# Start of a two-layer graph attention kernel: the k weights' load moved ahead of one bias row and two masks

## The chip, the cores and the metric

The kernel runs on the 8 cores of one Trainium2 chip. Every core runs the same program on its own 8 of the 64 graphs, and nothing passes between cores. The metric is device time in microseconds of the slowest core. Engines are named as in the profile: PE (TensorE matmul), PEld (its weight load), DVE (VectorE), ACT (ScalarE), POOL (GpSimd) and SP (SyncE), which issues every load here.

## The reference

For each graph of 128 rows and 512 columns, h = relu(layernorm(x)), and x plus the following is returned (8 heads of 64, all in float32):

```python
eq, nk, nv = lin(h, q), lin(h, k), lin(h, v)          # "q", "k", "v" below
edge = ln(attn(eq, nk, nv, adj.T) + h, norm1)
nq = lin(h, e2n_q)                                    # "q2"
ek, ev = lin(edge, e2n_k), lin(edge, e2n_v)           # "ek", "ev"
node = ln(h + attn(nq, ek, ev, adj), norm2)
out = ln(node + lin(gelu(lin(node, w1)), w2), norm3)
```

`lin` is x @ w.T + bias with 512 x 512 weights for the first six (w1 and w2 are 512 x 2048 and back); `attn` masks scores where the adjacency is not positive.

## The kernel before

A core treats its graphs in two groups of four. Products keep float32 accuracy by splitting each operand into a high part (rounded to the matmul format) and a low part (the remainder); a product of 512-deep rows is then 12 matmuls: four pieces of the depth, three pairs of parts each.

**Staging of the weights.** The six weights come in the order v, q, k, q2, ek, ev (`W_ORDER`). Each is loaded whole, 1 MB, into one of three staging buffers in turn: v and q2 into the one that the profile shows as part of `proj_q` (its name is `proj_q2`; the profile drops trailing digits), q and ek into `proj_ek`, k and ev into `val_ev`. In the same way the load of the q2 weights reads `proj_q<-in_w_q` and its high part `w_q_hi<-proj_q`, while the load of the q weights reads `proj_ek<-in_w_q`. ACT makes the high parts of q, k and q2 (`split_hi`, four instructions each), DVE and POOL the low parts (`split_lo`).

**The queue of loads.** SP issues loads in the order of its program, all to one queue: four rows of x, four pieces of the v weights, the q weights, `col` (column biases, 12 KB), the two bias rows `bias_v` and `bias_ev` (each repeated to 128 partitions, 256 KB written), two masks of 256 KB each (`in_adj_by_edge`, `in_adj_by_node`, moved in pieces of 128 floats, 512 bytes), then the k weights. The loads of q2, ek and ev follow, each behind a wait until DVE or POOL is done with the buffer's former content.

**The first tiles.** PE computes the first nine output tiles in the order of `FIRST_TILES`: v of graph 0, four tiles of q, four of k, 12 matmuls each, all at line 1003. Two banks take turns, so tile n waits until tile n - 2 was taken out of its bank (`evac`). Tile 0 is taken out by DVE, which adds `bias_v`; tiles 1 to 8 by ACT, which adds a column of `col`. ACT's program is fixed:

```python
            act.wait_ge(s_const, 48)
            for n in range(len(FIRST_TILES)):
                evac(n)
                if n in (1, 4):
                    for k in range(KT):
                        split_hi(2 if n == 1 else 3, k)
```

so the four splits of the k weights stand behind the evacuation of tile 1 and ahead of that of tile 2, and the four of q2 stand between those of tiles 4 and 5. After the nine tiles come the scores (line 1042) and, written out in `attention_steps`, the units of attention with the other tiles between them. DVE adds the mask to the scores after POOL has turned the adjacency into 0 and -1e30 (`make_mask`). The ev tiles, the only use of `bias_ev`, come after the first eight units.

**The semaphore `s_const`** counts 16 for each of `col`, `bias_v` and `bias_ev`. ACT waits for 48 ahead of all evacuations, DVE ahead of that of tile 0.

Of the kernel before, what the change touches and what calls it, by code (L numbers as in the profile page):

```python
# [30 lines left out]
P = 128  # L31
# [298 lines left out]
def wait_alone(eng, sem, value):  # L330

    if value > 0:
        eng.wait_ge(sem, value)
        eng.nop(nofuse=True)


def build(nc, x, adj_by_layer, w, cols, bias_rows, n2, w1, w2, ffn_cols, ffn_rows, out):
# [10 lines left out]
    with ctx:  # L348
        def sb(name, shape, dt=F32, scope=ctx):
            return scope.enter_context(nc.sbuf_tensor(name, shape, dt))  # L350

        def sem(name):
            return ctx.enter_context(nc.semaphore(name))
# [22 lines left out]
        with ExitStack() as scope:  # L376
# [5 lines left out]
            bias_row = {k: sb(f"bias_{k}", [P, D], F32, scope) for k in ("v", "ev")}  # L382
# [55 lines left out]


        s_const, s_ident0, s_ident, s_ones = sem("s_const"), sem("s_ident0"), sem("s_ident"), sem("s_ones")  # L440
        s_first = [sem(f"s_first{k}") for k in range(KT)]
        s_stage = [sem(f"s_stage{i}") for i in range(3)]
        s_hi, s_lo = {who: sem(f"s_hi_{who}") for who in HI_BY}, {who: sem(f"s_lo_{who}") for who in LO_BY}
# [39 lines left out]
        def wait_lo(eng, i, k):  # L483

            for who, pieces in LO_BY.items():
                if (i, k) in pieces:
                    eng.wait_ge(s_lo[who], pieces.index((i, k)) + 1)
# [13 lines left out]
        @block.sync  # L501
        def _(sp):

            for b in range(GB):
                dst, landed = (x_row, s_xin) if b < 2 else (h_row, s_xfirst)
                sp.dma_start(dst[b % 2][:, :], x_v[0, b]).then_inc(landed[b % 2], 16)
            for i, kind in enumerate(W_ORDER):
                if i >= 3:
                    for k in range(KT):
                        wait_lo(sp, i - 3, k)  # L510
                pieces = w[kind].rearrange("(k p) n -> p k n", p=P)
                if i == 0:
                    for k in range(KT):
                        sp.dma_start(stage_of[kind][:, k, :], pieces[:, k, :]).then_inc(s_first[k], 16)
                else:
                    sp.dma_start(stage_of[kind], pieces).then_inc(s_stage[i % 3], 16)
                if i == 1:
                    sp.dma_start(col[:, :, :], cols).then_inc(s_const, 16)
                    for kk, src in zip(("v", "ev"), bias_rows):
                        sp.dma_start(bias_row[kk][:, :], src.partition_broadcast(P)).then_inc(s_const, 16)  # L520
                    for layer in range(2):
                        sp.dma_start(mask[layer][:, :, :], adj_v[layer][0]).then_inc(s_adj[layer], 16)
            sp.wait_ge(s_turn[("h", 0)], GB)
            sp.dma_start(h_row[0][:, :], x_v[0, 0]).then_inc(s_hin[0], 16)

            for step in steps:
                if step[0] == "load_x":
                    b = step[1]

                    wait_alone(sp, s_turn[("h", b // 2)], GB if b < 2 else b - 1)  # L530
                    sp.dma_start(x_row[b % 2][:, :], x_v[1, b]).then_inc(s_xin[b % 2], 16)
                elif step[0] == "load_h":
                    run, b = step[1:]

                    wait_alone(sp, s_add, LAYER_UNITS * run + 2 * b - 2)
                    sp.dma_start(h_row[b % 2][:, :], x_v[run // 2, b]).then_inc(s_hin[b % 2], 16)
                elif step[0] == "load_adj":
                    g, layer = divmod(step[1], 2)
                    wait_alone(sp, s_masked, (layer + 1) * LAYER_UNITS)
                    sp.dma_start(mask[layer][:, :, :], adj_v[layer][g]).then_inc(s_adj[layer], 16)  # L540
                elif step[0] == "apply" and step[1] == 1:
                    b = step[2]
                    wait_alone(sp, s_apply, GB + b + 1)
                    sp.dma_start(n2_v[0, b], row[b][:, :]).then_inc(s_n2out[b], 16)
                elif step[0] == "load_early":
                    wait_alone(sp, s_scores, UNITS + LAYER_UNITS)
                    sp.dma_start(ffn_col[:, :, :], ffn_cols[0]).then_inc(s_ffn_col, 16)
                    sp.dma_start(bias_up[:, :], ffn_cols[1]).then_inc(s_ffn_col, 16)
                    for b in range(GB):
                        wait_alone(sp, s_n2out[b], 16)  # L550
                        sp.dma_start(n_row[0][b], n2_v[0, b]).then_inc(s_n2in[b], 16)
                elif step[0] == "prep_load" and step[1] < PREPS:
                    i = step[1]
                    if i < 2:
                        wait_alone(sp, s_turn[("h", 1)], 3 + i)
                    else:
                        wait_alone(sp, s_prep_lo, i - 1)
                    sp.dma_start(x_row[i % 2][:, :], prep_src[i]).then_inc(s_prep_in[i % 2], 16)
                elif step[0] == "load_rows":
                    wait_alone(sp, s_act, 5)  # L560
                    wait_alone(sp, s_prep_lo, PREPS)
                    wait_alone(sp, s_apply, GROUPS * 2 * GB)
                    for dst, src in zip((gain2, shift2, bias_down, gain3, shift3[:, :]), ffn_rows):
                        sp.dma_start(dst, src.partition_broadcast(P)).then_inc(s_rows, 16)
                elif step[0] == "load_res":
                    g, b = step[1:]
                    if g == 0:
                        wait_alone(sp, s_act, EARLY_UPS)
                        wait_alone(sp, s_shift2, 1)
                    else:  # L570
                        wait_alone(sp, s_out, b + 1)
                    sp.dma_start(x_res[b], x_v[g, b]).then_inc(s_res_in[b], 16)
                elif step[0] == "out":
                    g, b = step[1:]
                    if (g, b) in SHARED_OUTS:
                        wait_alone(sp, s_out_shared, b + 1)
                    else:
                        wait_alone(sp, s_out, g * GB + b + 1 - g * len(SHARED_OUTS))
                    sp.dma_start(out_v[g, b], n_row[g][b]).then_inc(s_store[b], 16)
            for b in range(GB):  # L580
                sp.wait_ge(s_store[b], 16 * GROUPS)
# [99 lines left out]
        def _(act):  # L681
# [56 lines left out]
            keep()  # L738
            for k in range(KT):
                split_hi(1, k)  # L740
            act.wait_ge(s_const, 48)
            for n in range(len(FIRST_TILES)):
                evac(n)
                if n in (1, 4):
# [3 lines left out]
            for step in steps:  # L748
# [3 lines left out]
                elif step[0] == "h_again":  # L752

                    run, b = step[1:]
# [12 lines left out]
                elif step[0] == "apply":  # L767
                    run, b = step[1:]
# [10 lines left out]
                elif step[0] == "prep_hi":  # L779
                    i = step[1]  # L780
# [19 lines left out]
                elif step[0] == "out" and step[1:] in SHARED_OUTS:  # L800
                    g, b = step[1:]
# [6 lines left out]
        def _(dve):  # L808
# [36 lines left out]
            def evac(n):  # L845
                kind, _, b = TILES[n]
                if kind not in ("v", "ev"):
                    return
                dve.wait_ge(s_tile, n + 1)
                dst = (val_v if kind == "v" else val_ev)[:, b, :, 0:HD]  # L850
                nc.vector.tensor_tensor(dst, ps_tile[n % 2][:, :].rearrange("p (h d) -> p h d", h=H),
                                        bias_row[kind][:, :].rearrange("p (h d) -> p h d", h=H),
                                        ALU.add).then_inc(s_evac[n % 2], 1)
# [12 lines left out]
            for i, k in LO_BY["dve"][KT:]:  # L866
                split_lo(i, k)
                if (i, k) == (1, 1):
                    dve.wait_ge(s_const, 48)
                    evac(TILE_NO[("v", 0, 0)])  # L870

            for step in steps:
                if step[0] == "shift":

                    unit = step[1]
                    layer, v = divmod(unit % UNITS, LAYER_UNITS)
                    src = ps_scores[unit % 2][:, :].rearrange("p (j k) -> p j k", j=HU)
# [12 lines left out]
                elif step[0] == "norm":  # L890

                    unit = step[1]
                    run, b, par = unit // LAYER_UNITS, (unit % LAYER_UNITS) // 2, unit % 2
                    src = ps_av[par][:, 0:HU * HV].rearrange("p (j d) -> p j d", d=HV)
# [14 lines left out]
                elif step[0] == "ln_row":  # L909
                    run, b = step[1:]  # L910
                    dve.wait_ge(s_add, run * LAYER_UNITS + 2 * b + 2)
                    stats(run * GB + b, row[b][:, :], st_row[:, b, :], mv_row[:, b, :], s_bn_row, s_mv_row)
                elif step[0] == "ln_x":
                    b = step[1]
# [3 lines left out]
                elif step[0] == "prep_lo":  # L918
                    i = step[1]
# [11 lines left out]
                elif step[0] == "add_res":  # L931
                    g, b = step[1:]
# [3 lines left out]
                elif step[0] == "stats":  # L936
                    g, b = step[1:]
# [4 lines left out]
                elif step[0] == "moments":  # L942
                    g, b = step[1:]
# [5 lines left out]
                elif step[0] == "centre":  # L949

                    g, b = step[1:]
# [6 lines left out]
                elif step[0] == "out" and step[1:] not in SHARED_OUTS:  # L958
                    g, b = step[1:]
# [204 lines left out]
```

## Time and profile before

| | |
|---|---|
| Time, median of 3 runs (lowest, highest) | 420.78 us (419.88, 423.66) |
| Span of the profiled execution, slowest core (core 7) | 416.6 us |
| Spans of the 8 cores | 409.8 to 416.6 us |
| PE busy on core 7 | 396.8 us, 95% |
| DVE, ACT, POOL busy | 58%, 41%, 30% |

The page gives the profiled execution's span, from the first to the last instruction of a core; the device time of that same execution is not given beside it. The median of the runs is 4.2 us above the span. Times in the trace count from the start of a core's span.

### The profile page before, as it was taken

Reading aid. Unit: us, or ns where it says so; the run is one execution under the profiler, and the core shown is the slowest. Engines: PE = TensorE matmul, PEld = TensorE weight load, DVE = VectorE, ACT = ScalarE, POOL = GpSimd, SP = SyncE. Lnnn points to the kernel's source line nnn. Section 1 sums busy time; section 2 is a strip of 40 time slices with the busy share of each in tenths; the row PEclk is TensorE's granted clock in tenths of the full one; section 3 lists DMA queues with packets and bytes.
Section 4 is the critical chain, followed back from the end, with each engine's and each line's share of the span. In section 5 each row is a group of like instructions: output and inputs, shape, how many; then the busy total and the mean of one; then the engine's idle time right before and its main releaser. Section 6 shows DMA issues by size and latency. Waiting matters only on the chain.

```text
span 416.6 us, 5808 instructions; the slowest of 8 cores (409.8 to 416.6 us)
## 1 busy us (share of the span) xinstructions
PE 396.8 (95%) x2104; PEld 330.1 (79%) x2104; DVE 242.9 (58%) x417; ACT 172.1 (41%) x306; POOL 124.8 (30%) x169
## 2 busy tenths in 40 slices
PE   6879997999999999999999999999999999999993
PEld 5658886887888888887878888788888888888872
DVE  4622477744356669985556876763882756522166
ACT  3433464755344555775635765532330111111010
POOL 4510287332022324322001234002960128900015
PEclk9698998999999999999999999999999999999998
DMA  7986001130001323443101432334200013000002
GB/s 205 228 270 205 0 2 36 42 101 2 0 2 50 102 78 106 123 108 121 52 26 56 124 101 76 102 77 131 96 2 0 26 52 126 2 0 0 2 0 101
DMA packets 18315, 30.54 MB, mean 73 GB/s; under 512 B 2032, under 2 KB 4080, under 8 KB 18288
## 3 DMA queue, kind: packets, MB, share of 16 engines
q1 hardware_dynamic: 18288, 30.18, 24.4%
q8 instruction: 17, 0.28, 0.3%
q14 instruction: 10, 0.08, 0.1%
HBM read 27.03 MB, written 3.15 MB: 72 GB/s over the span
## 4 chain that ended last, share of the span: by engine, by line
PE 78%; DVE 5%; DMA 5%; POOL 4%; ACT 3%; SPq 2%; issue 2%; POOLq 0%; DVEq 0%
PE bank L1003 45%; PE bank L1012 20%; PE bank L1064 5%; DMA val_ev<-in_w_k 4%; PE bank L1042 4%; PE bank L1051 3%; PE bank L972 2%; DVE prob L888 1%; ACT row L770 1%; DVE peak L886 1%; DMA x_row<-in_ffn_w 1%; DVE prob L883 1%; POOL ln_row L602 1%; POOL w_ev_lo L613 1%; ACT w_k_hi L713 1%
## 5 line engine op out<-in xcount | busy, mean ns | idle before, releaser
L644 POOL TENSOR_TENSOR row<-row,h_row 128x256 f32<-128x256 f32 x32 | 23.9, 746 | 97.4 <-DVE row L902 97.3
L797 ACT ACTIVATE proj_k<-bank,bias_up 128x512 f32<-128x512 f32 x24 | 16.5, 689 | 80.9 <-PE bank L1003 80.9
L1003 PE MATMUL bank<-hT_hi,w_q_hi 128*128 128x512 f32 x96 | 40.0, 416 | 2.8 <-ACT proj_q L727 2.8
L928 DVE CAST act_hi<-proj_k 128x512 fp32r<-128x512 f32 x24 | 16.7, 695 | 37.8 <-PE bank L1012 37.4
L1003 PE MATMUL bank<-hT_hi,w_q_lo 128*128 128x512 f32 x96 | 38.2, 398 | 0.0
L1003 PE MATMUL bank<-hT_lo,w_q_hi 128*128 128x512 f32 x96 | 37.9, 395 | 0.0
L762 ACT ACTIVATE prob<-prob 128x512 f32<-128x512 f32 x32 | 20.1, 629 | 33.5 <-DVE prob L888 33.5
L883 DVE TENSOR_TENSOR prob<-bank,mask 128x512 f32<-128x512 f32 x32 | 21.9, 684 | 12.3 <-PE bank L1042 12.3
L751 ACT ACTIVATE probT<-bank 128x512 f32<-128x512 f32 x32 | 19.1, 596 | 21.8 <-PE bank L1051 21.8
L670 POOL TENSOR_SCALAR var_out<-mv_out 128x1 f32<-128x1 f32 x8 | 5.1, 634 | 73.6 <-DVE mv_out L948 73.6
L888 DVE TENSOR_TENSOR prob<-prob,peak 128x512 f32<-128x512 f32 x32 | 23.6, 738 | 1.1
L1003 PEld LDWEIGHTS bank<-hT_hi,w_q_hi 128*128 128x128 f32 x96 | 18.2, 189 | 6.5 <-ACT proj_q L727 3.3
L930 DVE TENSOR_TENSOR act_lo<-proj_k,act_hi 128x512 fp32r<-128x512 f32 x24 | 22.4, 934 | 0.8
L1051 PE MATMUL bank<-ident,prob 128*128 128x128 f32 x128 | 20.2, 280 | 2.8 <-ACT prob L762 2.7
L886 DVE TENSOR_REDUCE peak<-prob 128x4 f32<-128x512 f32 x32 | 22.0, 686 | 1.1
L1003 PEld LDWEIGHTS bank<-hT_hi,w_q_lo 128*128 128x128 f32 x96 | 18.3, 191 | 4.2
L896 DVE RECIPROCAL recip<-bank 128x4 f32<-128x4 f32 x32 | 5.5, 173 | 26.9 <-PE bank L1064 24.1
L1003 PEld LDWEIGHTS bank<-hT_lo,w_q_hi 128*128 128x128 f32 x96 | 18.4, 192 | 3.3
L1003 PE MATMUL bank<-hT_hi,w_k_hi 128*128 128x512 f32 x48 | 19.6, 409 | 0.0
L1003 PE MATMUL bank<-hT_lo,w_k_hi 128*128 128x512 f32 x48 | 18.9, 393 | 0.0
L1051 PEld LDWEIGHTS bank<-ident,prob 128*128 128x128 f32 x128 | 14.3, 144 | 5.8 <-ACT prob L762 3.7
L1003 PE MATMUL bank<-hT_hi,w_k_lo 128*128 128x512 f32 x48 | 18.8, 391 | 0.0
(192 smaller groups left out, 1072.3 us busy)
## 6 DMA issues: line engine op xcount, KB each, us to landing
x_row<-in_ffn_w SPq DMA_DIRECT2D x32, 256.0 KB, 2.7
h_row<-in_x SPq DMA_DIRECT2D x18, 256.0 KB, 2.6
val_v<-in_x SPq DMA_DIRECT2D x8, 256.0 KB, 3.4
x_row<-in_x SPq DMA_DIRECT2D x6, 256.0 KB, 4.0
proj_q<-in_w_v SPq DMA_DIRECT2D x4, 256.0 KB, 6.7
proj_ek<-in_w_q SPq DMA_DIRECT2D x1, 1024.0 KB, 11.1
val_ev<-in_w_k SPq DMA_DIRECT2D x1, 1024.0 KB, 17.3
proj_q<-in_w_q SPq DMA_DIRECT2D x1, 1024.0 KB, 14.7
```

Source lines behind the costliest of these rows:

```text
L644: nc.gpsimd.tensor_tensor(dst, dst, parity_heads(h_row[b % 2][:, :], par), ALU.add).then_inc(s_add, 1)
L751: nc.scalar.activation(probT[:, :], ps_probT[:, :], ACT.Copy).then_inc(s_pt_evac, 1)
L762: nc.scalar.activation(prob[unit % 2][:, :], prob[unit % 2][:, :], ACT.Exp, scale=SCALE).then_inc(s_exp, 1)
L883: nc.vector.tensor_tensor(dst, src, mask[layer][:, v // 2, :].unsqueeze(1).broadcast_to([P, HU, P]), ALU.add).then_inc(s_masked, 1)
L886: nc.vector.tensor_reduce(peak[:, unit % 2, :], dst, AX.X, ALU.max).then_inc(s_peak, 1)
L888: nc.vector.tensor_tensor(dst, dst, peak[:, unit % 2, :].unsqueeze(2).broadcast_to([P, HU, P]), ALU.subtract).then_inc(s_shift, 1)
L928: nc.vector.tensor_copy(hi, act_f(f)).then_inc(s_act_hi, 1)
L930: nc.vector.tensor_tensor(lo, act_f(f), hi.bitcast(F32), ALU.subtract).then_inc(s_act, 1)
L1003: last = nc.tensor.matmul(ps_tile[n % 2][:, :], lhsT, rhs, start=(k == 0 and i == 0), stop=(k == KT - 1 and i == 2))
L1012: mm = nc.tensor.matmul(ps_down[b][:, :], a[:, b * P:(b + 1) * P], c[t], start=(start and i == 0), stop=(stop and i == 2))
L1051: last = nc.tensor.transpose(ps_probT[:, j * P:(j + 1) * P], prob[unit % 2][:, j * P:(j + 1) * P], ident[:, :])
L1064: last = nc.tensor.matmul(ps_av[par][:, j * HV:(j + 1) * HV], probT[:, j * P:(j + 1) * P], (val_ev if layer else val_v)[:, b, 2 * j + par, ...
```

## The change

On SP the load of the k weights moves up behind that of `bias_v`; `bias_ev` and the two masks follow it. No load is added, dropped or changed. `bias_ev` gets a semaphore of its own, for which DVE waits once, ahead of the first ev tile's evacuation, and the two waits on `s_const` ask for 32 (`col` and `bias_v`) in place of 48.

```diff
+        s_bias_ev = sem("s_bias_ev")
...
                 if i == 1:
                     sp.dma_start(col[:, :, :], cols).then_inc(s_const, 16)
-                    for kk, src in zip(("v", "ev"), bias_rows):
-                        sp.dma_start(bias_row[kk][:, :], src.partition_broadcast(P)).then_inc(s_const, 16)
+                    sp.dma_start(bias_row["v"][:, :], bias_rows[0].partition_broadcast(P)).then_inc(s_const, 16)
+                elif i == 2:
+                    sp.dma_start(bias_row["ev"][:, :], bias_rows[1].partition_broadcast(P)).then_inc(s_bias_ev, 16)
                     for layer in range(2):
                         sp.dma_start(mask[layer][:, :, :], adj_v[layer][0]).then_inc(s_adj[layer], 16)
...
-            act.wait_ge(s_const, 48)
+            act.wait_ge(s_const, 32)
...
                 dve.wait_ge(s_tile, n + 1)
+                if (kind, b) == ("ev", 0):
+                    dve.wait_ge(s_bias_ev, 16)
...
-                    dve.wait_ge(s_const, 48)
+                    dve.wait_ge(s_const, 32)
                     evac(TILE_NO[("v", 0, 0)])
```

SP's loads from the q weights to those of q2, before; a row is a load, destination and source:

```order
L516 DMA proj_ek<-in_w_q 128x4x512
L518 DMA col<-in_cols 128x24
L520 DMA bias_v<-in_n2e_v_b 128x512
L520 DMA bias_ev<-in_e2n_v_b 128x512
L522 DMA mask<-in_adj_by_edge 128x4x128
L522 DMA mask<-in_adj_by_node 128x4x128
L516 DMA val_ev<-in_w_k 128x4x512
L516 DMA proj_q<-in_w_q 128x4x512
```

The same stretch of SP now:

```order
L517 DMA proj_ek<-in_w_q 128x4x512
L519 DMA col<-in_cols 128x24
L520 DMA bias_v<-in_n2e_v_b 128x512
L517 DMA val_ev<-in_w_k 128x4x512
L522 DMA bias_ev<-in_e2n_v_b 128x512
L524 DMA mask<-in_adj_by_edge 128x4x128
L524 DMA mask<-in_adj_by_node 128x4x128
L517 DMA proj_q<-in_w_q 128x4x512
```

The k weights (`val_ev<-in_w_k`) passed three loads; the q2 weights (last row) keep their place behind all of them.

On ACT, which evacuates the tiles that PE waits for, the first tiles now read as follows; `[waits ...]` names the semaphores, `s_stage2` that of the k weights and `s_stage0` that of the q2 weights:

```order
L729 ACTIVATE proj_q<-bank,col 128x512 [waits s_tile,s_const]
L715 ACTIVATE w_k_hi<-val_ev 128x512 [waits s_stage2] x4
L729 ACTIVATE proj_q<-bank,col 128x512 [waits s_tile] x3
L715 ACTIVATE w_q_hi<-proj_q 128x512 [waits s_stage0] x4
L729 ACTIVATE proj_k<-bank,col 128x512 [waits s_tile] x4
```

Before, these rows stand in the same order (lines 727 and 713); none moved, and only the count that the first waits for changed.

On DVE the evacuations of the ev tiles, with the wait that is new:

```order
L830 CAST eT_hi<-proj_ek 128x4x128 [waits s_turned_edge0]
L832 TENSOR_TENSOR eT_lo<-proj_ek,eT_hi 128x4x128 [waits s_turn_hi_edge0]
L855 TENSOR_TENSOR val_ev<-bank,bias_ev 128x8x64 [waits s_bias_ev,s_tile]
L855 TENSOR_TENSOR val_ev<-bank,bias_ev 128x8x64 [waits s_tile]
L830 CAST eT_hi<-proj_ek 128x4x128 [waits s_turned_edge0]
```

Before, the same five stand there, both evacuations waiting for `s_tile` alone.

## Rows read from the trace of the kernel before

**Rows 1.** Spans and granted PE clock of all cores.

```profile
core 0: 411.0 us, clock 0.985
core 1: 416.5 us, clock 0.979
core 2: 409.8 us, clock 0.987
core 3: 414.1 us, clock 0.988
core 4: 416.5 us, clock 0.984
core 5: 413.3 us, clock 0.983
core 6: 410.9 us, clock 0.987
core 7: 416.6 us, clock 0.980
```

**Rows 2.** Chain that ended last, core 7: start us, us, what.

```profile
9.60 17.30 DMA val_ev<-in_w_k
26.90 0.02 issue
26.93 2.19 ACT w_k_hi L713 x4
```

**Rows 3.** Timeline of PE, core 7: start, us, work, [idle before <- releaser].

```profile
18.55 0.39 PE L1003 MATMUL bank<-hT_hi,w_q_hi 128*128 128x512 f32 x1
...
29.74 0.50 PE L1003 MATMUL bank<-hT_hi,w_q_hi 128*128 128x512 f32 x1 [2.84 <-ACT proj_q L727]
...
45.20 1.56 PE L1042 MATMUL bank<-proj_k,proj_q 64*128 64x128 f32 x16
```

**Rows 4.** Timeline of ACT, core 7: evacuation of tile 1.

```profile
21.57 0.69 ACT L727 ACTIVATE proj_q<-bank,col 128x512 f32<-128x512 f32 x1 [3.75 <-PE bank L1003]
```

**Rows 5.** Stretches, core 7: busy PE PEld DVE ACT POOL, PEclk, DMA, GB/s.

```profile
32.00:34.00 2.00, 2.00 (x6) 1.52 (x6) 0.00 (x0) 0.00 (x0) 0.00 (x0) 0.50 0.76 83
```

**Rows 6.** Timeline of PE, core 2: first q matmul, first scores.

```profile
17.84 0.40 PE L1003 MATMUL bank<-hT_hi,w_q_hi 128*128 128x512 f32 x1
...
39.70 1.56 PE L1042 MATMUL bank<-proj_k,proj_q 64*128 64x128 f32 x16
```

**Rows 7.** Timeline of PE, core 4: first q matmul, two gaps, first scores.

```profile
18.11 0.40 PE L1003 MATMUL bank<-hT_hi,w_q_hi 128*128 128x512 f32 x1
...
22.27 0.50 PE L1003 MATMUL bank<-hT_hi,w_q_hi 128*128 128x512 f32 x1 [1.25 <-DVE val_v L851]
...
31.06 0.79 PE L1003 MATMUL bank<-hT_hi,w_q_hi 128*128 128x512 f32 x1 [3.05 <-ACT proj_q L727]
...
46.45 1.56 PE L1042 MATMUL bank<-proj_k,proj_q 64*128 64x128 f32 x16
```

**Rows 8.** Timeline of SP, core 7: start of a load's issue, us it took.

```profile
6.40 0.78 SPq L520 DMA_DIRECT2D bias_v<-in_n2e_v_b  x1
...
9.60 3.20 SPq L516 DMA_DIRECT2D val_ev<-in_w_k  x1
...
15.24 0.94 SPq L516 DMA_DIRECT2D proj_q<-in_w_q  x1
```

**Rows 9.** Loads, core 7, first 45 us: KB each, us from issue to landing.

```profile
proj_q<-in_w_q SPq DMA_DIRECT2D x1, 1024.0 KB, 14.7
...
val_ev<-in_w_ev SPq DMA_DIRECT2D x1, 1024.0 KB, 7.7
bias_v<-in_n2e_v_b SPq DMA_DIRECT2D x1, 256.0 KB, 9.9
```

**Rows 10.** Timeline of DVE, core 7: evacuation of tile 0.

```profile
19.65 0.69 DVE L851 TENSOR_TENSOR val_v<-bank,bias_v 128x512 f32<-128x512 f32 x1 [2.07 <-DMA bias_ev<-in_e2n_v_b]
```

**Rows 11.** Timeline of POOL, core 7: the first mask.

```profile
22.89 1.95 POOL L594 TENSOR_SCALAR mask<-mask 128x512 f32<-128x512 f32 x1 [2.91 <-DMA mask<-in_adj_by_edge]
```

**Rows 12.** Tile bias_ev, core 7: ns min/median/max, first and last start us.

```profile
L851 DVE TENSOR_TENSOR val_ev<-bank,bias_ev x8: 677/691/692, 90.5 to 212.8; 128x512 f32<-128x512 f32 x8
```

## The prediction

> **What bounds the kernel now.** I read the spans of the cores first. Three cores need 410 to 411 us, two 413 to 414, three 416.5 [rows 1]. The program is the same everywhere and the metric is the slowest, so the question is what the slow three have that the fast three have not. Then I followed the chain of waits of core 7: its early part rests on the load of the k weights, issued at 9.60 and landed at 26.90, and on the four splits of them by ACT behind it [rows 2]. PE's timeline shows what that costs. PE starts the q tiles at 18.55, runs three of them, and stands idle 2.84 us until 29.74, released by ACT's evacuation of a q tile [rows 3]. It is not the k weights themselves that PE lacks there: ACT has taken out tile 1 by 21.57 + 0.69 = 22.26 [rows 4], then waits in its program for the k weights, and the evacuation of tile 2, whose bank PE needs for the fourth q tile, is queued behind their splits. After the gap the granted clock is 0.50 in the stretch 32 to 34 us, the lower of its two levels, 1.2 GHz [rows 5]; no work explains that but the gap ahead of it.
>
> A fast core prices both effects together. On core 2, from the first q matmul to the first scores, the same 96 matmuls take 39.70 - 17.84 = 21.86 us [rows 6]; on core 7 they take 45.20 - 18.55 = 26.65 [rows 3]. The difference, 4.79 us, is 2.84 of gap and 1.95 of slow clock and small change. Core 4 has two gaps, 1.25 behind DVE's evacuation of tile 0 and 3.05 of the kind of core 7; there the stretch takes 46.45 - 18.11 = 28.34, 6.48 more than on core 2 [rows 7].
>
> What follows the first scores is nearly the same on all: 416.6 - 45.20 = 371.4 on core 7, 370.0 on core 4, 370.1 on core 2 [rows 1, 3, 6, 7]. So time won before the scores reaches the end, provided that nothing later is tied to the clock on the wall.
>
> **The change part by part.** *The k weights pass three loads (bias_ev, two masks, 768 KB).* They will stand directly behind bias_v, which landed at 6.40 + 9.9 = 16.3 [rows 8, 9]. When do they land? The trace shows no such order, so I bound it. At best they take what the next megabyte took: the q2 weights landed at 15.24 + 14.7 = 29.94, 3.04 behind the k weights, which gives 16.3 + 3.0 = 19.3 [rows 2, 8, 9]. At worst they save only the bytes at that quick rate: 768 KB are 0.75 x 3.04 = 2.3 us, and 26.90 - 2.3 = 24.6. Between the two lies the mean pace of the whole stretch: 1.75 MB in 26.90 - 16.3 = 10.6 us is 6.1 us for one, landing at 22.4. I take 22.4, as it is the pace of the very stretch into which the load moves; both ends stay for the range.
>
> How early is enough? From landing to PE's restart it took 29.74 - 26.90 = 2.84 us (splits, evacuation, release) [rows 2, 3], and PE ran out of work at 29.74 - 2.84 = 26.90. So a landing by 24.06 leaves no gap, and one before 22.26 wins nothing more, since ACT is at tile 1 until then [rows 4]. At 22.4 the gap on core 7 is 0; at 24.6 it is 0.5. Without a gap I expect no slow clock, as on core 2. Core 7 wins 4.79.
>
> *The waits for 32 in place of 48.* DVE waited for bias_ev until 19.65 to evacuate tile 0 [rows 10]; it will go on once the tile is there. On core 7 this frees nothing for PE, whose second q tile needs that bank about 12 matmuls after 18.55, at 18.55 + 12 x 21.86 / 96 = 21.3, later than 19.65 + 0.69. On core 4 it takes away the 1.25 us gap [rows 7], so that core 4 wins up to 6.48.
>
> *What moves behind.* The three loads that are passed will be complete when the k weights were before, at 26.90 on core 7, as the bytes ahead of that point are the same. The first mask is then ready by 26.90 + 1.95 = 28.9 at the latest, where POOL began it at 22.89 [rows 11]; DVE wants it behind the scores, at 40.4 and later, so 11 us cover it. Nothing else waits on POOL there. The new wait of DVE for bias_ev stands at 90.5 us [rows 12], over 60 us after the landing; DVE's queue behind it waits for nothing. Both cost 0. SP's issues are the same in number; that of the k weights held SP for 3.20 us, to 12.80, and SP was to issue the q2 weights only at 15.24 [rows 8]. If the three short issues are held instead, 2.4 us cover that, and behind it the queue itself, which is full until 26.90.
>
> *What is late next.* With the gap gone PE reaches the third k tile, which needs the evacuation of the first, at 18.55 + 72 x 21.86 / 96 = 34.9. ACT takes that out behind the splits of q2, so by the same 2.84 the q2 weights must land by 32.1. They land at 29.94 on core 7 [rows 8, 9], and all bytes ahead of them are the same. 2.2 us cover it, less on a core whose queue is slower.
>
> **The sum.** Core 7: 416.6 - 4.8 = 411.8. Core 4: 416.5 - 6.5 = 410.0. Core 1, at 416.5, I take as core 7: 411.7. Cores 0, 2 and 6 have little to win and stay at 411.0, 409.8 and 410.9; cores 3 and 5 fall to about 411 [rows 1]. Slowest 411.8: 4.8 us less. Against the profiled execution's span of 416.6, with the 4.2 us between it and the median unchanged, the time is 420.78 - 4.8 = 416.0.
>
> **The rivals.** *The masks cost only their bytes.* Then the k weights land 2.3 us earlier and no more. Core 7 would be nearly healed, core 4 not: its gaps come to 3.05 + 1.25 - 2.3 = 2.0 us, and if the slow clock stays with them it wins 2.3 only: 416.5 - 2.3 = 414.2 and 418.4 in the measure; without the slow clock some 416.5. Taken as 417.8. For it: the quick megabyte. Against it: 1.75 MB took 10.6 us where the quick pace would make 5.3, so this stretch holds something dearer than bytes. The Trainium skill (DMA: Bandwidth & Descriptors, Specifications) puts the smallest transfer at line rate at 512 bytes, which is the size of a mask's piece; by that rule the masks cost bytes alone and this rival is the forecast, 417.8, while the pace of the stretch on core 7 speaks against it.
>
> *The slow spell belongs to the time, not to the loads.* All eight cores load at once; if whatever slows the queue between 16 and 23 us strikes whoever is in it, the k weights take 10 us from 16.3 and land at 26.3. Core 7 wins 0.6, and the time is 420.2. For it: cores with the same program differ by 7 us at the scores. Against it: what is queued less by 768 KB should come out sooner at any pace.
>
> *A new wait behind the q2 weights.* On cores where they land after 32.1 (by core 7's clock) PE stands at the third k tile. A miss of 1 us gives back 1: 417.0; with the slow clock as well, 419.
>
> *Slower.* SP could be held behind a full queue by bias_ev and the masks, as it was 3.20 us at the k weights, and so issue the q2 weights late. From issue to landing a load that finds little ahead of it took 7.7, that of the ev weights [rows 9]. Issued at 26.9, they land at 34.6: a gap of 2.5 and 1.95 of slow clock, and the gain is gone. That is the point from which it decides; issued at 30 they land at 37.7, a gap of 5.6, with the clock 7.5 against 4.8 won: 423.5. Against it: 2.4 us of SP's time are free, and 12 more are hidden in the queue.
>
> **How the numbers follow.** 1% of 420.78 is 4.2 us, so the bound for faster by over 1%, about what a measurement can tell, is 416.6, right above my 416.0. Full gain: 0.56, with its own range 415.0 to 417.2, since a core that now ends at 411 could meet a tail of 371.4 in place of 370.0, or have none. Bytes alone: 0.16. New wait at q2: 0.14. Slow spell in time: 0.10. Slower: 0.04. The range reaches from 414.9 to 419.2, through the full gain and most of the two that give half of it back; outside lie the spell in time, the slower case and the tails. Faster by over 1%: three quarters of the full gain, and a third of the bytes' and q2's cases, 0.52. Slower by over 1%: 0.02, half of the slower case. Within 1%: 0.46.
>
> **What would show it.** Right: on every core the k weights land by 24, PE has no gap between the first q matmul and the scores, the clock there is 1.00, the first scores stand near 40, the spans of the cores lie within 3 us, and the slowest is near 412. DVE evacuates tile 0 without a wait for a load. Wrong: a PE gap left behind `proj_q` on the slow cores (landing mis-sized), a gap at the third k tile behind ACT's q2 splits, an issue of the q2 weights after 24 us, or scores at 40 with an end that did not move, which would mean that something after the scores is tied to another clock than the chain.

## The result and the profile after

| | before | after |
|---|---|---|
| Time, median of 4 runs (lowest, highest) | 420.33 us (419.49, 423.66) | 413.92 us (413.23, 414.85) |
| Ratio, 95% interval | | 0.9834 [0.9804, 0.9865] |
| Profiled execution: longest span, mean of the 8 spans | 416.6, 413.6 us | 412.7, 410.8 us |

The changed kernel is 6.4 us faster by the medians, and its time is 1.0 us below the range's lower end. Executions that fell in a slower state of the chip are left out of the medians and ratios from here on. A ratio is an estimate with its interval, not the quotient of the two medians, from which it differs by up to 0.3%. For the runs of after both the time and the spans are known: longest spans of 412.7, 411.5, 412.1 and 411.1, times 2.15, 2.07, 2.18 and 2.13 us above them.

The spans and granted clocks of the cores, which answer to [rows 1]:

```profile
core 0: 410.9 us, clock 0.989
core 1: 409.8 us, clock 0.988
core 2: 412.5 us, clock 0.987
core 3: 411.4 us, clock 0.988
core 4: 410.2 us, clock 0.987
core 5: 408.7 us, clock 0.991
core 6: 412.7 us, clock 0.984
core 7: 410.5 us, clock 0.987
```

The spans reach over 4.0 us where they reached over 6.8, and the late group of 416.5 is gone. Cores 2 and 6, which were among the three shortest spans before, are now the two longest.

SP on core 7 (start of a load's issue, us it took), for [rows 8]:

```profile
6.48 0.44 SPq L520 DMA_DIRECT2D bias_v<-in_n2e_v_b  x1
6.96 0.62 SPq L517 DMA_DIRECT2D val_ev<-in_w_k  x1
7.63 1.61 SPq L522 DMA_DIRECT2D bias_ev<-in_e2n_v_b  x1
9.28 0.79 SPq L524 DMA_DIRECT2D mask<-in_adj_by_edge  x1
10.11 1.76 SPq L524 DMA_DIRECT2D mask<-in_adj_by_node  x1
15.18 3.21 SPq L517 DMA_DIRECT2D proj_q<-in_w_q  x1
```

The same loads, core 7, first 45 us (KB each, us from issue to landing), for [rows 9]:

```profile
val_ev<-in_w_k SPq DMA_DIRECT2D x1, 1024.0 KB, 16.1
proj_q<-in_w_q SPq DMA_DIRECT2D x1, 1024.0 KB, 15.8
bias_v<-in_n2e_v_b SPq DMA_DIRECT2D x1, 256.0 KB, 12.8
...
mask<-in_adj_by_node SPq DMA_DIRECT2D x1, 256.0 KB, 18.3
```

The k weights land at 6.96 + 16.1 = 23.1 where they landed at 26.90, those of q2 at 15.18 + 15.8 = 31.0, and the last mask at 28.4. A load that wasn't moved, `bias_v`, lands at 19.3 in place of 16.3.

ACT on core 7, for [rows 2, 4] (start, us, work, [idle before <- releaser]):

```profile
21.29 0.69 ACT L729 ACTIVATE proj_q<-bank,col 128x512 f32<-128x512 f32 x1 [3.30 <-PE bank L1007]
23.06 2.19 ACT L715 ACTIVATE w_k_hi<-val_ev 128x512 fp32r<-128x512 f32 x4 [1.07 <-DMA val_ev<-in_w_k]
25.16 0.67 ACT L729 ACTIVATE proj_q<-bank,col 128x512 f32<-128x512 f32 x1
```

ACT still waits for the k weights, 1.07 us, but has tile 2 out by 25.16 + 0.67 = 25.83, when PE still has work. So PE on core 7 shows no idle time between the first q matmul and the first scores, for [rows 3]:

```profile
18.01 0.39 PE L1007 MATMUL bank<-hT_hi,w_q_hi 128*128 128x512 f32 x1
...
40.20 1.56 PE L1046 MATMUL bank<-proj_k,proj_q 64*128 64x128 f32 x16
```

The stretch takes 40.20 - 18.01 = 22.19 us; it took 26.65. In the stretch from 32 to 34 us, for [rows 5] (busy PE, PEld, DVE, ACT, POOL; clock; DMA share; GB/s), the clock is 1.00 and PE issues 11 matmuls where it issued 6:

```profile
32.00:34.00 2.00, 2.00 (x11) 1.65 (x10) 2.00 (x4) 1.82 (x4) 0.00 (x0) 1.00 0.92 327
```

DVE's evacuation of tile 0 on core 7, for [rows 10]:

```profile
19.28 0.69 DVE L855 TENSOR_TENSOR val_v<-bank,bias_v 128x512 f32<-128x512 f32 x1 [1.53 <-DMA bias_v<-in_n2e_v_b]
```

POOL's first mask on core 7, for [rows 11]:

```profile
27.71 1.95 POOL L596 TENSOR_SCALAR mask<-mask 128x512 f32<-128x512 f32 x1 [7.56 <-DMA mask<-in_adj_by_edge]
```

The tile `bias_ev` on core 7 (ns min/median/max, first and last start in us), for [rows 12]:

```profile
L855 DVE TENSOR_TENSOR val_ev<-bank,bias_ev x8: 681/691/692, 83.9 to 206.3; 128x512 f32<-128x512 f32 x8
```

In these three rows DVE still waits for a load ahead of tile 0, now for `bias_v` itself. The mask is ready at 29.7, 10 us ahead of the scores; `bias_ev` is wanted at 83.9.

What is late next shows in the chain of waits of core 6, the slowest:

```profile
4.47 10.88 DMA proj_ek<-in_w_q
15.35 17.17 DMA proj_q<-in_w_q
...
32.55 2.19 ACT w_q_hi L715 x4
...
35.37 5.78 PE bank L1007 x24
```

The load in it is now that of the q2 weights, landed at 32.5, with ACT's splits of them and then the third k tile. PE's timeline on core 2 shows the same at that tile, for [rows 6]:

```profile
17.54 0.39 PE L1007 MATMUL bank<-hT_hi,w_q_hi 128*128 128x512 f32 x1
...
35.34 0.50 PE L1007 MATMUL bank<-hT_hi,w_k_hi 128*128 128x512 f32 x1 [0.92 <-ACT proj_k L729]
...
41.01 1.56 PE L1046 MATMUL bank<-proj_k,proj_q 64*128 64x128 f32 x16
```

The gap is 0.92 us there and 0.50 on core 6; the other six cores have none at that tile. It is not all that makes core 6 the slowest: of its 2.2 us over core 7, 0.9 stand at the scores (41.07 against 40.20) and 1.3 come behind them.

### The profile page after: what moved, and what is told of

It reads as the page before. It is cut to its first block, busy times and chain, and to the rows that moved or that the text cites. A ratio compares the mean times of both kernels' runs of the same rounds, so it can differ in the third digit from the quotient of the medians.

```text
span 412.7 us, 5810 instructions; the slowest of 8 cores (408.7 to 412.7 us)
## 1 busy us (share of the span) xinstructions
PE 394.9 (96%) x2104; PEld 328.8 (80%) x2104; DVE 242.8 (59%) x417; ACT 171.9 (42%) x306; POOL 124.7 (30%) x169
## 4 chain that ended last, share of the span: by engine, by line
PE 77%; DMA 7%; DVE 5%; POOL 4%; ACT 3%; issue 2%; SPq 1%; POOLq 0%; DVEq 0%
PE bank L1007 43%; PE bank L1016 20%; PE bank L1068 5%; DMA proj_q<-in_w_q 4%; PE bank L1046 4%; PE bank L1055 3%; DMA proj_ek<-in_w_q 3%; PE bank L976 2%; DVE prob L892 1%; ACT row L772 1%; DVE peak L890 1%; DMA x_row<-in_ffn_w 1%; DVE prob L887 1%; POOL ln_row L604 1%; POOL w_ev_lo L615 1%
## 5 line engine op out<-in xcount | busy, mean ns | idle before, releaser
L887 DVE TENSOR_TENSOR prob<-bank,mask 128x512 f32<-128x512 f32 x32 | 21.9, 685 | 10.3 <-PE bank L1046 10.3
L934 DVE TENSOR_TENSOR act_lo<-proj_k,act_hi 128x512 fp32r<-128x512 f32 x24 | 22.4, 934 | 0.8
```

Of the source, the lines that this page charges most:

```text
L887: nc.vector.tensor_tensor(dst, src, mask[layer][:, v // 2, :].unsqueeze(1).broadcast_to([P, HU, P]), ALU.add).then_inc(s_masked, 1)
L934: nc.vector.tensor_tensor(lo, act_f(f), hi.bitcast(F32), ALU.subtract).then_inc(s_act, 1)
```

## Experiments

Landings named as means are over the 8 cores of one profiled execution. "From q to k" is the time between the landings of the q and of the k weights: 10.2 us before, 6.2 after. The kernels of a group ran on one chip with the kernel before.

**First group (before: 422.67 us). Which part of the change does it?**

*The semaphore alone*, with the old order of loads:

```diff
-                    for kk, src in zip(("v", "ev"), bias_rows):
-                        sp.dma_start(bias_row[kk][:, :], src.partition_broadcast(P)).then_inc(s_const, 16)
+                    sp.dma_start(bias_row["v"][:, :], bias_rows[0].partition_broadcast(P)).then_inc(s_const, 16)
+                    sp.dma_start(bias_row["ev"][:, :], bias_rows[1].partition_broadcast(P)).then_inc(s_bias_ev, 16)
...
-            act.wait_ge(s_const, 48)
+            act.wait_ge(s_const, 32)
```

(and DVE's two waits as in the change)

> The loads keep their old order (bias_ev and the masks ahead of the k weights); only the semaphore of bias_ev and the two waits are as in the changed kernel. Theory (the k weights' landing holds ACT, and through it PE): on the cores where the k weights land after about 24 us the PE gap of about 3 us behind proj_q and the spell at half clock stay; only a gap of about 1 us behind DVE's evacuation of tile 0 can vanish, on the cores where bias_ev is late. Time 419 to 420.5, ratio 0.997 to 1.000. Rival (the wait for bias_ev was the cost, on DVE and ACT): all of the gain, ratio near 0.985.

Measured: 421.84 us, 0.9982 [0.9958, 1.0006]. No core waits for `bias_ev` at tile 0 any more, and the time doesn't move by an amount that the interval tells from zero: PE's gap behind the k weights stays, on five cores. On core 3, the slowest with 420.8 us, ACT waits 6.37 us for them, and PE then shows:

```profile
32.40 0.79 PE L1006 MATMUL bank<-hT_hi,w_q_hi 128*128 128x512 f32 x1 [4.50 <-ACT proj_q L728]
```

*The masks alone behind the k weights*, `bias_ev` ahead of them and the waits for 48 kept:

```diff
                         sp.dma_start(bias_row[kk][:, :], src.partition_broadcast(P)).then_inc(s_const, 16)
+                elif i == 2:
                     for layer in range(2):
```

> Only the two masks go behind the k weights; bias_ev stays ahead of them and the waits stay at 48. Theory: 512 of the 768 KB and all the 512-byte pieces are out of the way; the k weights land 2 to 4 us earlier than before, near 23 to 24.5 on the slow cores, so most of the gap goes, but the wait for bias_ev stays: ratio 0.985 to 0.990. Rival (the masks cost only their bytes at the quick pace, 1.5 us): gaps of 1 to 2 us stay on the slow cores, ratio 0.992 to 0.996.

Measured: 415.74 us, 0.9851 [0.982, 0.9883]. From q to k takes 7.5 us, the k weights land at 21.9 to 25.1, and of the gaps behind ACT 0.43 and 0.23 are left, on two cores. Most of the change's gain comes from the masks' place. The 256 KB of `bias_ev` that stay ahead are not free either: 7.5 - 6.2 = 1.3 us, in one profile of each.

*Another order on ACT*, with the loads as before: the k weights' splits behind the evacuation of tile 3.

```diff
-                if n in (1, 4):
+                if n in (3, 4):
                     for k in range(KT):
-                        split_hi(2 if n == 1 else 3, k)
+                        split_hi(2 if n == 3 else 3, k)
```

> All loads and waits as in the kernel before; on ACT the four splits of the k weights stand behind the evacuation of tile 3 in place of tile 1. Theory (PE stands because the evacuation of tile 2 is queued behind splits that wait for the k weights): PE does the fourth q tile without a gap, at most about 1 us is left at the first k tile where the k weights land after 28, no spell at half clock, and the time falls nearly as in the changed kernel, ratio 0.984 to 0.990, although the k weights land as late as before (26 to 28). Rival (PE lacks the k weights themselves, or the queue of loads sets the pace): the gap only moves to the first k tile and the time stays, ratio 0.996 to 1.002.

Measured: 417.28 us, 0.9892 [0.9862, 0.9921]. The k weights land as late as before, 23.5 to 30.2, and it is this kernel that shows that PE didn't lack them at the fourth q tile. On core 2, where they land at 30.2, ACT has tiles 2 and 3 out ahead of them:

```profile
24.59 0.69 ACT L727 ACTIVATE proj_q<-bank,col 128x512 f32<-128x512 f32 x1 [2.58 <-PE bank L1003]
27.31 0.69 ACT L727 ACTIVATE proj_q<-bank,col 128x512 f32<-128x512 f32 x1 [2.03 <-PE bank L1003]
30.25 2.19 ACT L713 ACTIVATE w_k_hi<-val_ev 128x512 fp32r<-128x512 f32 x4 [2.25 <-DMA val_ev<-in_w_k]
```

and behind them PE stands only 1.76 us, at the first k tile, though the weights came 3.3 us later than on core 7 of before, where the gap was 2.84 [rows 3]:

```profile
31.75 0.47 PE L1003 MATMUL bank<-hT_hi,w_k_hi 128*128 128x512 f32 x1 [1.76 <-DVE w_k_lo L836]
```

What it leaves is on its slowest core, 7: 2.15 us at the second q tile behind DVE, whose wait for `bias_ev` this kernel keeps.

*`bias_ev` and masks behind the q2 weights too*:

```diff
-                    for kk, src in zip(("v", "ev"), bias_rows):
-                        sp.dma_start(bias_row[kk][:, :], src.partition_broadcast(P)).then_inc(s_const, 16)
+                    sp.dma_start(bias_row["v"][:, :], bias_rows[0].partition_broadcast(P)).then_inc(s_const, 16)
+                elif i == 3:
+                    sp.dma_start(bias_row["ev"][:, :], bias_rows[1].partition_broadcast(P)).then_inc(s_bias_ev, 16)
```

(the loop over the masks follows, and the waits are those of the change)

> The changed kernel with bias_ev and the masks behind the q2 weights as well. Theory (what is late next in the changed kernel is the split of the q2 weights on ACT, which gave gaps of 0.9 and 0.5 us at the third k tile on two cores): the q2 weights land at 24 to 29 in place of 25 to 32, that gap is gone everywhere, scores begin by 41 on all cores; ratio to the kernel before 0.980 to 0.983, about 1 us better than the changed kernel. Rival (the masks become late, or the later loads are pushed back into the attention): same or slower than the changed kernel, ratio 0.984 to 0.990, with a wait for the mask on POOL or DVE at the first scores.

Measured: 415.6 us, 0.9857 [0.9822, 0.9891]. The gap at the third k tile is gone on all cores (the q2 weights land at 23.5 to 26.8), and the first mask, ready at 30.60 + 1.95 = 32.55 on core 1, still comes in time. But the time is not below what the change itself gave; the 0.98 to 0.983 expected was too much. The longest span was 413.4, on a core with no gap over 0.3 us and scores at 41.86. Nor were later loads pushed back so far that it cost time: from the scores to the end the cores take 369.8 to 371.5 us, as in the changed kernel.

**Second group (before: 421.12 us). Bytes or pieces, the clock, and the number itself.**

*The masks ahead of the k weights*, `bias_ev` behind them:

```diff
                     for layer in range(2):
                         sp.dma_start(mask[layer][:, :, :], adj_v[layer][0]).then_inc(s_adj[layer], 16)
+                elif i == 2:
+                    sp.dma_start(bias_row["ev"][:, :], bias_rows[1].partition_broadcast(P)).then_inc(s_bias_ev, 16)
```

> As the changed kernel, but the two masks stay ahead of the k weights and bias_ev alone goes behind; waits at 32. To be read by the time from bias_v's landing to that of the k weights, mean of the 8 cores: it was 10.3 us in the kernel before (three loads between) and 4.1 in the changed one (none between). If the 512-byte pieces of the masks are dear (what I now hold): 8 us or more, PE gaps of 1 to 3 us on the slow cores, time 417 to 420. Rival (masks cost their bytes at the quick pace, 1.5 us): 5.5 to 6.5 us, hardly a gap, time within 2 us of the changed kernel.

Measured: 419.38 us, 0.996 [0.992, 1.0]. From `bias_v` to the k weights 6.9 us, not 8 or more, and not the rival's 5.5 to 6.5: the masks cost less than I held, and more than that rival has it. As a mean over all cores the distance from `bias_v` to the k weights is 9.5 in the kernel before and 4.2 in the changed one, not the 10.3 and 4.1 of the expectation. From q to k 8.3. The time came as expected. The profiled execution was one of the quick ones (longest span 414.9); PE's gaps behind ACT were there on four cores, 0.38 to 1.51 us.

*The same 512 KB in pieces of 2 KB*: two rows of x, which nothing needs, are loaded between `bias_v` and the k weights; `bias_ev` and the masks follow. ACT waits for these rows ahead of the evacuation of tile 7, since their place is written then.

```diff
+                    for j in range(2):
+                        sp.dma_start(proj_k[:, 2 + j, :], x_v[1, j]).then_inc(s_fill, 16)
...
+                if n == 7:
+                    act.wait_ge(s_fill, 32)
```

> As the changed kernel, but two loads of x rows (256 KB each, in 2 KB pieces, into a buffer not yet in use, nothing reads them) stand between bias_v and the k weights: the bytes of the masks without their small pieces; ACT waits for them only at the seventh evacuation. If bytes are what counts, from bias_v's landing to that of the k weights it takes the same as with the masks there; if the small pieces are dear, 5.5 to 6 us here against 8 or more there. Time: 1.5 us of later landing is inside the slack on most cores, within 1.5 us of the changed kernel; the loads behind come 1.5 us later.

Measured: 417.28 us, 0.9892 [0.9845, 0.9938]. From `bias_v` to the k weights 5.6 us, from q to k 6.8. Against the masks, the same bytes delay the k weights by 1.3 to 1.5 us less. The two intervals of time overlap, so it is the landings alone that separate them. They are one profile each, where the unchanged order of loads gave 9.9 to 11.0 us from q to k in five profiles, and the changed one 5.9 to 6.7 in three. The rows are also read from another array than the masks. Against the changed kernel's ratios, 0.9834 here and 0.9868 further down, the time is 1.0 to 2.4 us longer, where 1.5 at most was expected. On its slowest core, 0, the q2 weights landed at 34.4 and the gap stood at the third k tile:

```profile
37.21 0.50 PE L1012 MATMUL bank<-hT_hi,w_k_hi 128*128 128x512 f32 x1 [1.94 <-ACT proj_k L732]
```

*PE kept busy in the gap* of the kernel before, by six products ahead of the fourth q tile whose results nothing reads:

```diff
+                if n == 4:
+                    for _ in range(6):
+                        nc.tensor.matmul(ps_av[0][:, 0:P], ident[:, :], ident[:, :], start=True, stop=True)
```

> The kernel before with six added products of the identity (2.75 us of PE, by its first products, result unused) ahead of the fourth q tile, where PE stands idle on the slow cores. Theory (the gap brings the spell at half clock, 1.95 us together with small change): on cores whose gap was about 3 us the products lie in the gap, cost nothing there, and no half clock follows before the scores; cores without a gap lose about 2.7 us. Slowest cores gain 1.5 to 2: ratio 0.993 to 0.998. Rival (the clock falls for another reason at that place): the spell stays on those cores, ratio 1.000 to 1.007.

Measured: 418.62 us, 0.9939 [0.9913, 0.9965]. The time is in the theory's range, but its profiled execution took 424.62 us, the longest of its runs, and its rows don't stand for the median. In these rows the lower clock stands behind the gaps that are left on cores 2, 6 and 7 (5.53, 2.08 and 1.90 us). On cores 3 and 4, which have no gap, the stretch from the first q matmul to the scores takes 23.2 us, so that the six products cost 1.3 us there, not the 2.75 of the expectation. So this run did not isolate the price of the clock by itself. The first profile of before comes nearer to it. Its core 3 had a gap of 3.16 us and the granted clock at 1.00 from the gap to the scores:

```profile
18.70 0.39 PE L1003 MATMUL bank<-hT_hi,w_q_hi 128*128 128x512 f32 x1
...
30.19 0.50 PE L1003 MATMUL bank<-hT_hi,w_q_hi 128*128 128x512 f32 x1 [3.16 <-ACT proj_q L727]
...
44.02 1.56 PE L1042 MATMUL bank<-proj_k,proj_q 64*128 64x128 f32 x16
```

There the stretch is 44.02 - 18.70 = 25.32 us, 0.30 above the 21.86 and the gap together, where core 7, with the lower clock, is 1.95 above. By these two cores the clock is 1.65 us of the 4.79.

*The kernel before, profiled again.*

> The kernel before, profiled once more. What I now hold of my miss: the profiled execution on which I summed (slowest core 416.6) was a light one, and what lies around the span is 2.1 us, not 4.2. Then this one has a slowest core of 418 to 421, on which the k weights land at 28 to 30 with a PE gap of 3.5 to 5 us and half clock behind it, and the device time is 1.8 to 2.2 above its longest span. Rival (4 us lie around the span of this kernel, and the changed one takes less around its span): slowest core 416 to 417 with a device time of 420 to 421.

Measured: 422.76 us, longest span 420.6 on core 7, 2.16 below the time, as expected, and not the rival's 416 to 417; the mean of the spans is 414.5. The chain of core 7 begins with the k weights, landed at 29.6:

```profile
10.77 18.82 DMA val_ev<-in_w_k
```

PE there has both kinds of gap that core 4 had in [rows 7]:

```profile
23.08 0.50 PE L1003 MATMUL bank<-hT_hi,w_q_hi 128*128 128x512 f32 x1 [1.45 <-DVE val_v L851]
...
32.43 0.79 PE L1003 MATMUL bank<-hT_hi,w_q_hi 128*128 128x512 f32 x1 [3.62 <-ACT proj_q L727]
...
49.05 1.56 PE L1042 MATMUL bank<-proj_k,proj_q 64*128 64x128 f32 x16
```

and the lower clock in all three stretches behind the second:

```profile
32.00:34.00 2.00, 1.57 (x4) 1.28 (x5) 0.78 (x2) 0.96 (x2) 0.00 (x0) 0.50 0.33 128
34.00:36.00 2.00, 2.00 (x6) 1.52 (x5) 0.00 (x0) 0.00 (x0) 0.00 (x0) 0.50 0.34 61
36.00:38.00 2.00, 2.00 (x6) 1.60 (x5) 0.00 (x0) 0.04 (x1) 0.00 (x0) 0.50 0.76 176
```

From the first q matmul, at 18.73, to the scores it took 49.05 - 18.73 = 30.32 us, 8.5 above the 21.86 of a core without a gap [rows 6]; the core 7 on which the forecast rested was 4.79 above.

**Third group (before: 420.68 us). The changed kernel again, and a version that needs both loads later.**

*The changed kernel again.*

> The changed kernel once more, beside the next one on the same chip, to compare the two: ratio to the kernel before 0.980 to 0.987.

Measured: 415.63 us, 0.9868 [0.9838, 0.9897]. Here the k weights landed at up to 25.2, and the gap behind ACT was back on two cores, 2.02 and 0.79 us; on a third the q2 weights landed at 33.8 and PE stood 1.58 at the third k tile. The median of the longest spans is 413.6. The gain holds, the missing gaps of the first profile don't in every execution.

*The changed kernel with ACT's splits later*, those of k behind tile 2's evacuation, those of q2 behind tile 6's:

```diff
-                if n in (1, 4):
+                if n in (2, 6):
                     for k in range(KT):
-                        split_hi(2 if n == 1 else 3, k)
+                        split_hi(2 if n == 2 else 3, k)
```

> The changed kernel with ACT's splits of the k weights behind the evacuation of tile 2 (was 1) and those of the q2 weights behind that of tile 6 (was 4). Theory (PE waits for evacuations queued behind splits, so the remaining gaps of up to 1 us on the cores with late loads go when the splits stand later): no PE gap behind ACT between the first q matmul and the scores on any core, time 0.3 to 1 us under the changed kernel of the same call. Rival (what is left of the spread comes from the first 18 us and from the clock later on): same as the changed kernel within 0.3 us.

Measured: 414.89 us, 0.9853 [0.9825, 0.9881]. No core has a PE gap behind ACT, and the scores begin by 41.3 on all. ACT on core 2, where the q2 weights landed at 31.9, no longer waits for a load ahead of either set of splits:

```profile
25.07 0.69 ACT L729 ACTIVATE proj_q<-bank,col 128x512 f32<-128x512 f32 x1 [1.97 <-PE bank L1007]
25.66 2.18 ACT L715 ACTIVATE w_k_hi<-val_ev 128x512 fp32r<-128x512 f32 x4
...
36.54 2.18 ACT L715 ACTIVATE w_q_hi<-proj_q 128x512 fp32r<-128x512 f32 x4
```

It ran on the same chip as the changed kernel's second set of runs and its median is 0.7 us lower; the intervals overlap, so that it is better is not shown.

## Why the prediction missed, step by step

**The step that failed** is the last of the sum: "Against the profiled execution's span of 416.6, with the 4.2 us between it and the median unchanged, the time is 420.78 - 4.8 = 416.0." The longest span itself was forecast well: 411.8, and the four longest spans of after are 412.7, 412.1, 411.5 and 411.1. What lies around the longest span is not 4.2 us but 2.07 to 2.18 in these runs, and 1.75 to 2.26 over all executions of the experiments. 411.8 + 2.1 = 413.9 is the measured 413.92. The other 2 us of the 4.2 were a difference between executions. A span of 416.6 would have been a time of some 418.7, where no run of before took less than 419.07, in the 43 executions of it that were timed beside the experiments; their longest spans are 417.1 to 421.8, with a median of 419.6, and 416.6 lies below all of them. In the runs of the result, before ends at about 420.33 - 2.1 = 418.2, on a core that is later than core 7 was in the one profile; the second profile of before shows such a core, with 8.5 us to win in place of 4.79. I took a constant from one execution's span and other executions' median, and so took 4.8 us for the gain of the kernel, when it was the gain of one light execution.

Two things in this were luck. The 411.8 was summed for core 7, which ended at 410.5, and for core 1, taken as 411.7, which ended at 409.8; cores 2 and 6, expected at 409.8 and 410.9, made up for it with 412.5 and 412.7. And the changed kernel's second set of runs, on another chip, took 415.63 us, which the range holds: there the longest spans had a median of 413.6, 1.8 over the forecast, and this hides the same 2 us around them.

**Diagnosis of the bound: held.** PE's gap came from ACT's order, not from PE's need of the k weights at that tile: the order alone, changed, gave 0.9892 with the weights as late as ever.

**Landing of the k weights, 22.4 on core 7 within 19.3 to 24.6: held**, at 23.1, but not by its terms. `bias_v`, put at 16.3, landed at 19.3, and the k weights came 3.8 us behind it in place of 6.1; the two errors nearly cancel, so that the number was near by luck. Over the cores the mean fell from 25.4 to 21.4, that is by 4.0 us, where the bytes at the quick pace make 2.3 and the forecast for core 7 was 4.5. "By 24 on every core" held in the first profile (19.0 to 23.0), not in the second.

**No gap, no slow clock, 4.79 won on core 7: nearly.** The stretch to the scores won 4.46, and from 18 us on the clock in it was 1.00 on every core. That a gap brings the lower clock was read from core 7; core 3 of the same profile, with 3.16 us of gap and no lower clock, shows that it need not. Core 7's span fell by 6.1; the rest is a start 0.54 earlier and a tail of 370.3 in place of 371.4, both of which differ from one execution to the next.

**The waits for 32: half right.** They freed DVE from `bias_ev`, but not from every load: I forecast tile 0's evacuation "without a wait for a load", and DVE waited 1.36 to 1.54 us for `bias_v` on cores 2, 6 and 7. PE's next matmuls on that bank were not held up by it. By themselves the waits gave nothing that could be measured (0.9982, with the interval reaching down to 0.9958).

**What moves behind: cost nothing, with one size off.** The loads that were passed were complete at 28.4 on core 7, not 26.90, and the q2 weights at 31.0, not 29.94. SP was not the trouble: it was held up to 3.7 us at the masks, and still issued the q2 weights at 14.6 to 15.5 on every core.

**The rivals.** *Masks cost only their bytes*: fell as the forecast of the time, since 4.0 us were won where it gives 2.3. In the landings, 512 KB of masks ahead of the k weights cost 8.3 - 6.2 = 2.1 us, and 512 KB in pieces of 2 KB cost 6.8 - 6.2 = 0.6, where three profiles of the changed order lie 0.8 apart. By the rule of the Trainium skill (DMA: Bandwidth & Descriptors, Specifications), which has pieces of 512 bytes at line rate, both would cost the same; these two runs disagree with it by 1.5 us, in one profile each. *New wait behind the q2 weights*: it happened, at 0.92 and 0.50 us on the two slowest cores, less than the 1 us it was priced at, and at 1.58 us on one core of the second profile; taking it away altogether gave no time that could be measured. *Slow spell in time*: fell, the k weights came 4 us sooner; that cores are unequal stayed (landings 19.0 to 23.0). *Slower through SP*: did not occur.

**What stays open:** why the same load lands up to 7 us apart on different cores, and how much of a core's difference comes from the first 18 us. The versions with few or none of those gaps left all end at 414 to 416 us, so it is likely, but not shown, that these differences and the tails behind the scores now decide the slowest core, more than the order of the loads.

## What to carry over

When the metric is the slowest of several cores, one profiled execution is one draw: fix the time around the span from an execution that has both figures, and treat the profile's slowest core as a sample of how late a core can be, not as the typical one. A load that is late hurts through the engine that waits for it in its program; what is queued behind that wait, here the evacuation of a tile, is what PE lacks, and either the load or the wait can be moved. When a load is moved ahead, look at the next one in the same pattern, and price the margin on the slowest core.

## What the runs showed of the hardware

- A load that keeps its place can land later when the loads behind it change. `bias_v` was issued on core 7 at 6.48 us against 6.40, yet in the three profiles with the changed order of loads (the changed kernel's two and that of the later splits) it landed a mean of 2.0 to 2.3 us behind the q weights, and up to 4.5; in the two profiles of before the mean was 0.7. With `bias_ev` and the masks behind the q2 weights it was 1.0, though the 1 MB of the k weights stood behind it there as well, so which of the later loads delays it is not shown.
- Between the second q tile and the scores the granted clock fell to its lower level only on cores on which PE had stood idle just before; not every such gap did it: on core 3 of the first profile of before a gap of 3.16 us did not, though gaps of 2.76 and 2.84 on cores 1 and 7 did; on core 0 of the changed kernel's second profile one of 2.02 did not, on core 0 of the second profile of before one of 2.13 did.
- From the scores to the end the cores of after take 369.9 to 371.7 us in the first profile. The three longest, 371.5 to 371.7 (cores 2, 3 and 6), show a spell of the lower clock near 64 us and the other five none; which cores have one changes between executions, and no experiment here touched it. The longest such tail seen was 373.9, on core 7 of the changed kernel's second profile, whose scores had been the earliest, at 39.16.
